# Paired low-rank halves, scale chains spread over two engines, fewer waits, a new order and constant products ahead of a hybrid block

### Which function is being tuned?

```python
# x: (4, 512, 512)
x = x + attn_a(layernorm(x));  x = x + ffn(layernorm(x))
x = x + attn_b(layernorm(x));  x = x + ffn(layernorm(x))

def attn_a(x):                       # H 512, 16 heads, DK = DV = 16, rank 64
    delta = shift_by_one_token(x) - x
    lr  = tanh((x + delta * mu_x) @ Wx1).reshape(b, t, 5, 64)      # "low rank"
    mus = einsum('btnr,hnr->btnh', lr, Wx2) + x_bias               # "mix"
    mr, mw, mk, mv, mg = (mus[:, :, i] for i in range(5))
    r, k, v = ((x + delta * m) @ W for m, W in ((mr, Wr), (mk, Wk), (mv, Wv)))
    w = tanh((x + delta * mw) @ Ww_a) @ Ww_b + bw
    g = tanh((x + delta * mg) @ Wg_a) @ Wg_b + bg
    for each token: o = r . (S + bonus * k v);  S = exp(-exp(w)) * S + k v
    return (head_norm(o) * silu(g)) @ Wo
def attn_b(x):                       # 8 heads of 64, rotary q and k
    s = (q @ k.T) * decay;  ret = group_norm(s @ v)                # over a head's 64 channels and all tokens
    return (mish(x @ wg.T) * ret) @ wo.T
def ffn(x):
    xn = (x - mean) * rsqrt(var + 1e-5) * gamma + beta
    return xn @ clip(round(w / (mean(abs(w)) + 1e-5)), -1, 1).T + bias
```

### What was edited?

- The third low-rank product (rank 64, used by g) is made in two halves, even chunks in rows 0 to 63 of the bank and odd chunks in rows 64 to 127, with 64 weight columns each. ACT copies the upper half out, DVE adds the lower one, and ACT takes two tanh of the sum.
- The scales of a layer norm were five or six steps on POOL. Now DVE makes the guarded variance in one step, POOL its power of -1/2, and DVE the shift in one step. The mean from row sums moves from POOL to DVE.
- In row 0 the token-shift product (xm from delta, mu and xn) is one DVE instruction; it was one on ACT and one on POOL.
- In the last row of the last feed-forward DVE makes the scaled value and ACT only the rounded copy, two chunks at a time; ACT made both. The bank there is free once the value has been made.
- Waits on PE that an earlier wait of the same engine covers are dropped.
- Sixteen products of a constant tile with itself stand at the head of PE's list. Their result is overwritten.
- The lists of all engines stand in a new order.

```diff
-        lr_psum = signal("lr_psum", 3)
+        lr_psum = signal("lr_psum", 4)
+        lr_copied = signal("lr_copied", 1)
+        lrg_ready = signal("lrg_ready", 1)
...
+            def warm_up(times):
+                pe.wait_ge(consts_set, 1)
+                for _ in range(times):
+                    nc.tensor.matmul(scan_sum[:, 0:P], wmean, wmean, start=True, stop=True)
...
+                reader, k = (lrg_ready, 1) if m == 2 else (lr_ready, lr_last[m])
+                dst = front.open(pe, ("lr", m, i), reader, i, k) if 0 in chunks else front.bank(("lr", m, i))
+                if i == 0 and m == lr_order[0]:
                     pe.wait_ge(wx1_loaded, 16)
                 for c in chunks:
-                    pe.wait_ge(xx_ready.sem, xx_ready.at(i, c + 1))
-                    mm = nc.tensor.matmul(dst[0:w, :], WA["wx1"][:, c, m * P:m * P + w], xm[2][:, c, :],
-                                          start=(c == 0), stop=(c == CC - 1))
-                    if c == CC - 1:
+                    if m == lr_order[0]:
+                        pe.wait_ge(xx_ready.sem, xx_ready.at(i, c + 1))
+                    if m < 2:
+                        mm = nc.tensor.matmul(dst[:], WA["wx1"][:, c, m * P:m * P + P], xm[2][:, c, :], start=(c == 0), stop=(c == CC - 1))
+                    else:
+                        mm = nc.tensor.matmul(dst[(LO, UP)[c % 2], :], WA["wx1"][:, c, 2 * P:2 * P + R], xm[2][:, c, :],
+                                              start=(c < 2), stop=(c >= 2))
+                    if c == CC - 1 or (m == 2 and c == CC - 2):
                         mm.then_inc(lr_psum.sem, 1)
...
             def project(s, hf, i, chunks):
...
-                if i == 0:
+                if i == 0 and hf == 0:
...
                 for c in chunks:
-                    pe.wait_ge(xm_ready.sem, xm_ready.at(i, s * CC + c + 1))
+                    if hf == 0:
+                        pe.wait_ge(xm_ready.sem, xm_ready.at(i, s * CC + c + 1))
...
             def unit_transposes(norm, u, k, i):
-                dst = front.open(pe, ("fT", norm, u, k, i), F_hi[norm], i, CC * u + 2 * k + 2)
+                last = (norm, i) == (NF2, B - 1)
+                dst = front.open(pe, ("fT", norm, u, k, i), *((F_val[norm], i, CC * u + 2 * k + 2) if last else (F_hi[norm], i, CC * u + 2 * k + 2)))
...
+            warm_up(16)
...
-                if i == 0 and c == 0:
-                    act.wait_ge(vecs_loaded, 16)
-                if i:
-                    act.wait_ge(proj_psum.sem, proj_psum.at(i - 1, proj_no[MG, 0]))
+                act.wait_ge(proj_psum.sem, proj_psum.at(i - 1, proj_no[MG, 0]))
                 act.wait_ge(delta_ready.sem, delta_ready.at(i, c + 1))
                 activation(xm[2][:, c, :], delta[:, c, :], ACT.Identity, xs_ready, scale=V["mu"][:, c:c + 1])
 
 
-            def low_rank(m, i):
-                src = front.bank(("lr", m, i))
+            def copy_low_rank(i):
+                act.wait_ge(lr_psum.sem, lr_psum.at(i, 4))
+                activation(lr[LO, 4, :], front.bank(("lr", 2, i))[UP, :], ACT.Copy, lr_copied)
+
+            def low_rank(m, e, i):
+                if m == 2:
+                    act.wait_ge(lrg_ready.sem, lrg_ready.at(i, 1))
+                    for to in (UP, LO):
+                        activation(lr[to, 4, :], lr[LO, 4, :], ACT.Tanh, lr_ready)
+                    return
                 act.wait_ge(lr_psum.sem, lr_psum.at(i, lr_order.index(m) + 1))
-                if m == lr_order[0] and i:
+                if m == lr_order[0] and e == 0 and i:
                     act.wait_ge(mus_psum.sem, mus_psum.at(i - 1, 5 * CC))
-                for e in range(2 if m < 2 else 1):
-                    for to in (LO, UP):
-                        activation(lr[to, 2 * m + e, :], src[(LO, UP)[e], :], ACT.Tanh, lr_ready)
+                for to in (LO, UP):
+                    activation(lr[to, 2 * m + e, :], front.bank(("lr", m, i))[(LO, UP)[e], :], ACT.Tanh, lr_ready)
...
+            def unit_high(u, k):
+                i, cs = B - 1, slice(2 * k, 2 * k + 2)
+                if k == 0:
+                    before = unit_before(NF2, i, u)
+                    if u:
+                        act.wait_ge(g_psum.sem, g_psum.at(i, CC))
+                        act.wait_ge(v_psum.sem, v_psum.at(i, TT))
+                        act.wait_ge(qk_psum.sem, qk_psum.at(i, 2 * PAIRS))
+                    else:
+                        act.wait_ge(before[0].out_psum.sem, before[0].out_psum.at(before[1], 2 * before[2] + 2))
+                act.wait_ge(F_val[NF2].sem, F_val[NF2].at(i, CC * u + 2 * k + 2))
+                nc.scalar.activation(split_of(NF2, i, u)[0][:, cs, 0:T // 2], f_val[:, cs, :], ACT.Copy).then_inc(F_hi[NF2].sem, 2)
...
+            def row_mean(norm, i):
+                dve.wait_ge(norm.sum_ready.sem, norm.sum_ready.at(i - norm.first, TT))
+                before = norm_before(norm, i)
+                if before:
+                    dve.wait_ge(before[0].xh_ready.sem, before[0].xh_ready.at(before[1], TT))
+                nc.vector.tensor_scalar(sc[:, 1, :], mv[:, :, 0], -1.0 / H, None, ALU.mult).then_inc(norm.mean_ready.sem, 1)
+
+
+            def ln_variance(norm, i, half=None):
+                at = slice(0, TT) if half is None else slice(2 * half, 2 * half + 2)
+                before = norm_before(norm, i)
+                if before and not half:
+                    dve.wait_ge(before[0].xh_ready.sem, before[0].xh_ready.at(before[1], TT))
+                dve.wait_ge(norm.mv_ready.sem, norm.mv_ready.at(i, at.stop))
+                part = 1.0 / H if (norm, i) in by_sums else 1.0
+                by, plus = (part * (1.0 + EPS), EPS * EPS) if norm.double else (part, EPS)
+                nc.vector.tensor_scalar(sc[:, 0, at], mv[:, at, 1], by, plus, ALU.mult, ALU.add).then_inc(norm.guarded.sem, 1)
+
+
+            def ln_shift(norm, i, half=None):
+                at = slice(0, TT) if half is None else slice(2 * half, 2 * half + 2)
+                dve.wait_ge(norm.rooted.sem, norm.rooted.at(i, at.stop // 2))
+                mean, by = (sc[:, 1, at], 1.0) if (norm, i) in by_sums else (mv[:, at, 0], -1.0)
+                done = norm.scale if half is None else norm.half_scale
+                nc.vector.scalar_tensor_tensor(sc[:, 3, at], mean, by, sc[:, 2, at], ALU.mult, ALU.mult).then_inc(done.sem, 1)
...
+            def shift(c, i):
+                if c == 0:
+                    dve.wait_ge(vecs_loaded, 16)
+                dve.wait_ge(delta_ready.sem, delta_ready.at(i, c + 1))
+                stt(xm[2][:, c, :], delta[:, c, :], V["mu"][:, c:c + 1], xnT[:, c, 1:T + 1], ALU.mult, ALU.add, xx_ready)
+
+
+            def add_low_rank(i):
+                bank = front.bank(("lr", 2, i))
+                dve.wait_ge(lr_copied.sem, lr_copied.at(i, 1))
+                tensor_tensor(lr[LO, 4, :], bank[LO, :], lr[LO, 4, :], ALU.add, lrg_ready)
...
+            def unit_value(u, c):
+                norm, i, k = NF2, B - 1, c // 2
+                src = front.bank(("fT", norm, u, k, i))[:, (c % 2) * T // 2:(c % 2 + 1) * T // 2]
+                if c % 2 == 0:
+                    before = unit_before(norm, i, u)
+                    dve.wait_ge(norm.xT_psum.sem, norm.xT_psum.at(i, 2 * u + k + 1))
+                    dve.wait_ge(F_lo[before[0]].sem, F_lo[before[0]].at(before[1], 2 * before[2] + k + 1))
+                nc.vector.tensor_scalar(f_val[:, c, :], src, V["gamma"][:, c:c + 1], V["beta"][:, c:c + 1], ALU.mult, ALU.add)\
+                    .then_inc(F_val[norm].sem, 1)
...
-                pool.wait_ge(mhalf_set, 7)
-
-            def row_mean(norm, i):
-                pool.wait_ge(norm.sum_ready.sem, norm.sum_ready.at(i - norm.first, TT))
-                before = norm_before(norm, i)
-                if before:
-                    pool.wait_ge(before[0].xh_ready.sem, before[0].xh_ready.at(before[1], TT))
-                tensor_tensor(sc[:, 1, :], mv[:, :, 0], minus_part[:], ALU.mult, norm.mean_ready)
-
-            def scales(norm, i, at, signal_step, row, shift_signal, sums):
-                k = 0
-
-                def step(*args):
-                    nonlocal k
-                    k += 1
-                    tensor_tensor(*args, signal_step)
-                    pool.wait_ge(signal_step.sem, signal_step.at(row, k))
-
-                mean, var = mv[:, at, 0], mv[:, at, 1]
-                a, nm, s, shift = (sc[:, n, at] for n in range(4))
-                pool.wait_ge(norm.mv_ready.sem, norm.mv_ready.at(i, at.stop))
-                if sums:
-                    step(a, var, part[:, at], ALU.mult)
-                    var = a
-                else:
-                    step(nm, mean, minus4[:, at], ALU.mult)
-                if norm.double:
-                    step(a, var, var_scale[:, at], ALU.mult)
-                    step(a, a, var_shift[:, at], ALU.add)
-                else:
-                    step(a, var, eps4[:, at], ALU.add)
```

(68 more changed lines are left out.)

665 lines of the change are left out of this document (319 added, 346 removed).

### Where does the old version spend its time?

One profiled execution on the slowest core, in us unless ns is written; L12 is line 12 of the kernel. 1 busy time (PEld: TensorE's weight loads), 2 busy tenths in 40 slices (PEclk: granted clock), 3 DMA queues, 4 the chain that ended last, 5 costly groups with the idle time before them and its releaser, 6 DMA issues. The chain is left out here.

```text
span 814.3 us, 9499 instructions
## 1 busy us (share of the span) xinstructions
PE 771.6 (95%) x3122; PEld 400.6 (49%) x3122; DVE 518.5 (64%) x779; ACT 362.5 (45%) x662; POOL 548.8 (67%) x688
## 2 busy tenths in 40 slices
PE   4799999999999999999589999999999999999995
PEld 2233333333333333443257766676666666676654
DVE  1157899998999999999536355533662545434551
ACT  4616522862185505856653535043612345134414
POOL 5366989988987988999743684245822665235844
PEclk9899999999999999999889999999999999999998
DMA  9301000000000000110140000000020000100002
GB/s 347 140 1 53 1 1 0 1 1 1 1 0 1 0 1 1 60 45 27 52 162 1 14 14 27 1 0 14 14 78 2 13 14 20 59 0 15 13 1 103
DMA packets 10927, 26.39 MB, mean 32 GB/s; under 512 B 1153, under 2 KB 2049, under 8 KB 10497
## 3 DMA queue, kind: packets, MB, share of 16 engines
q1 hardware_dynamic: 10880, 25.80, 9.0%
HBM read 21.60 MB, written 4.19 MB: 32 GB/s over the span
## 5 line engine op out<-in xcount | busy, mean ns | idle before, releaser
L1274 POOL TENSOR_TENSOR St<-St,rT 128x512 f32<-128x512 f32 x128 | 149.4, 1188 | 14.3 <-DVE St L1082 11.9
L1082 DVE TENSOR_TENSOR_SCAN St<-dT,bank 128x512 f32<-128x512 f32 x128 | 152.7, 1210 | 5.8 <-PE bank L498 3.4
L1274 POOL TENSOR_TENSOR xm<-xm,xnT 128x512 f32<-128x512 f32 x96 | 112.8, 1191 | 25.8 <-DVE xm L1017 23.7
L752 ACT ACTIVATE AT<-bank,c_shrink 128x512 f32<-128x512 f32 (+3 forms) x128 | 59.6, 532 | 107.8 <-PE bank L599 107.8
L752 ACT ACTIVATE xh<-x,sc 128x512 f32<-128x512 f32 x88 | 67.1, 786 | 74.4 <-POOL sc L1274 73.9
L1274 POOL TENSOR_TENSOR AT<-AT,c_causal 128x128 f32<-128x128 f32 x128 | 65.4, 533 | 49.5 <-ACT AT L752 48.5
L1014 DVE TENSOR_TENSOR x<-bank,x 128x512 f32<-128x512 f32 x64 | 43.8, 685 | 73.1 <-PE bank L543 43.1
L1014 DVE TENSOR_TENSOR bank<-bank,kT 128x512 f32<-128x512 f32 x128 | 84.7, 684 | 6.5 <-PE bank L485 6.3
L1017 DVE SCALAR_TENSOR_TENSOR xm<-bank,vecs,delta 128x512 f32<-128x512 f32 x80 | 57.2, 741 | 47.2 <-PE bank L435 47.1
L485 PE MATMUL bank<-vT,c_sel_row 32*128 32x512 f32 x256 | 62.0, 640 | 1.8 <-DVE St L1082 1.8
L624 PE MATMUL bank<-wo_b,retT 128*128 128x512 f32 x128 | 57.3, 597 | 0.0
(11 more groups left out here) (157 smaller groups left out, 1550.5 us busy)
## 6 DMA issues: line engine op xcount, KB each, us to landing
grow_of<-c_in_grow SPq DMA_DIRECT2D x14, 256.0 KB, 3.0
x<-x_in SPq DMA_DIRECT2D x3, 1024.0 KB, 11.6
out<-x SPq DMA_DIRECT2D x3, 1024.0 KB, 5.0
w_wx<-w_in_wx SPq DMA_DIRECT2D x1, 1280.0 KB, 7.5
x<-x_in SPq DMA_DIRECT2D x2, 512.0 KB, 3.9
x<-w_in_wq SPq DMA_DIRECT2D x1, 1024.0 KB, 13.2
mish<-w_in_q_b SPq DMA_DIRECT2D x2, 512.0 KB, 3.7
mish<-w_in_k_b SPq DMA_DIRECT2D x2, 512.0 KB, 3.6
```

The lines of the kernel that those rows point to most:

```text
L752: nc.scalar.activation(dst, src, func, **kw).then_inc(sig.sem, 1)
L1082: nc.vector.tensor_tensor_scan(St[:, m % RING, 1:T + 1], dT[turn_of(i, m // DV)][:], vb.bank(("vb", m, i))[:], 0.0, ALU.mult, ALU.add)\
L1274: nc.gpsimd.tensor_tensor(dst, a, b, op).then_inc(sig.sem, 1)
```

### How long did it take before?

| item | value |
| --- | --- |
| median of 3 runs | 817.57 us (816.41 to 820.55) |
| profiled execution, time | 816.18 us |
| profiled execution, span | 814.3 us |
| mean granted TensorE clock | 0.983 |
| PE busy | 771.6 us, 95% |
| POOL busy | 548.8 us, 67% |
| DVE busy | 518.5 us, 64% |
| ACT busy | 362.5 us, 45% |
| DMA | 26.39 MB, mean 32 GB/s |

### What did the forecast say?

The prediction took TensorE to bound the kernel nearly everywhere, with DVE and POOL close behind in the recurrence. Its terms summed as 817.6 - 6 - 4 - 3 - 2 = 802.6 us, given as 803 us, range 793 to 813.

### Did it help?

The kernel now needs 1.1% less time.

| kernel | median, us | runs | ratio to before, 95% interval |
| --- | --- | --- | --- |
| before | 817.4 (815.5 to 820.6) | 6 | |
| after | 809.4 (807.5 to 812.3) | 6 | 0.9893 (0.9865 to 0.9920) |

The medians are 8.0 us apart, 1.0%. The six executions after ran at mean granted clocks of 0.970 to 0.978: the two longest (812.3 and 812.0 us) at 0.970 both, the shortest (807.5 us) at 0.978. The profiled one took 812.0 us with a span of 810.2 us, near the upper end of the six. The profiled one of before took 816.2 us at 0.983, near the lower end of its own. So the two traces are 4.1 us apart where the medians are 8.0, and a difference of 2 us between them is near the scatter.

What follows compares the result with a forecast made beforehand.

Steps and rivals of the forecast that it cites:

- the strongest way to the other side: Recurrence: some 6 us more DVE work, or row-by-row scan waits lowering the clock, ends near 825 us; slower by over 0.5%: 0.05.
- Pairing, forecast 6 of 9 us: Third low-rank product: pairing halves makes 16.6 us about 7.5, saving 9 us of TensorE; 6 counted, as DVE has little slack.
- Start, forecast 4 us: Row 0: one DVE instruction per token-shift product ends them about 3 us earlier, and part of the clock returns; 4 us.
- End, forecast 3 us: Last row: value on DVE and a shorter scale chain end TensorE's 4.90 us idle 2 to 3 us earlier; 3 counted.
- Order, forecast 2 us: Near 360 to 400 us, TensorE idle 7 us of 40 at clock 0.91: new order's effect unreadable from diff; 2 us counted.

### Why was the prediction right in time and direction, and wrong in two terms?

The prediction was 803 us with a range of 793 to 813, and 809.4 us lies in it. That is partly luck: of the 15 us that it added up, about half came, and an order counted too low stood in for a start and an end counted too high.

**The main cause.** Two things made the measured 8.0 us. The third low-rank product costs TensorE 9.7 us where it cost 16.6; with it whole again in the otherwise unchanged kernel after, the time was 815.1 us (ratio to before 0.9963 for 0.9893), so it is worth 5.7 us (3.0 to 8.4). And the new order with the old parts put back took 814.2 us, ratio 0.9945 (0.9923 to 0.9966), worth 4.5 us. The dropped waits stayed dropped there and ACT's copy of the third low-rank result stayed in, and no run separates these two from the order. The two add up to 10.2 us, and the whole change has 8.7 us by its ratio of 0.9893 (on 818 us). So the other parts together cost 1.5 us, with an uncertainty of 2.3 us, which is nothing measurable.

```profile
L432 PE MATMUL bank<-xm,w_wx 128*64 128x512 f32 x32 | 9.7, 726 | 0.0
```

This row of the kernel after is the pairing's gain: the same 32 instructions of 64 weight columns, 16.6 us before. On this the Trainium skill, "TensorEngine Tiling (Array Packing)", section "When to Use Tiling", says that a weight side of 64 columns allows two tiles side by side, and the table in its section "Theoretical Speedup" gives up to twice the speed. The trace agrees in kind: it shows 1.7 times.

**The order was a condition and was not seen as one.** The prediction added the terms up, and called the order worth 2 us that could not be read. The pairing alone in the old order took 818.4 us, ratio 0.9999. All the parts in the old order took 836.6 us, ratio 1.0220. The same pairing that gains 5.7 us in the new lists gains nothing in the old. The result goes over ACT and DVE before the next product can read it, and TensorE waited 4.6 us for DVE's sum there, 2.9 us more in all than without the pairing; half clock behind such a wait cost some 1.6 us more. The other 2.3 us of the 6.8 that the pairing saved there are open. So the strongest way to the other side, as it was put (DVE with more work makes the rest wait), did exist as soon as the order was left as it was: with all parts in the old order TensorE waited 7.6 us for DVE from 20 to 330 us, and in the kernel before not at all. It is not the whole loss of 18 us. Over a third of that arose behind the recurrence, and its causes stay open.

**Pairing, forecast 6 of 9 us: 5.7.** The work saved was 6.9 us and not 9, since the pairs came to 303 ns per instruction and not to the 236 ns of the projection that the estimate rests on (9.7 us by 32, 15.1 by 64). The prediction took off a third because DVE has little slack. Of the 6.1 us of work between the kernel after and the same with the product whole, 5.7 came through; the interval of 3.0 to 8.4 allows a third, too, so it can't be called too large. The 6 us came out right with too large a saving and perhaps too large a discount, which is luck in part.

**Start, forecast 4 us: at most 2.5 in the trace, nothing in the medians.** The shift products end by 17.5 us instead of 20.4, as forecast, and the tanh behind them starts at 19.4 instead of 25.6 us, the first scan at 67.2 instead of 69.7. These rows of the kernel after show it:

```profile
12.53 4.98 DVE L1052 SCALAR_TENSOR_TENSOR xm<-delta,vecs,xnT 128x512 f32<-128x512 f32 x4 [4.15 <-POOL delta L1368]
...
19.43 2.44 ACT L771 ACTIVATE lr<-bank 64x512 f32<-64x512 f32 x4 [5.71 <-PE bank L430]
```

The earlier tanh needs ACT's new list. With start and end alone changed in the old lists it started at 25.6 us as before, behind four row sums that wait for a transfer; with the new order and the old parts it started at 21.5.

Of these 6.2 us the first scan keeps 2.5, and the trace shows where about two more went. In the new order DVE's list has a reduction, the sum of the feed-forward weights' absolute values, in front of its first read of a mix product. It stood at 47.7 us before. Now it waits until 25.6 us for the weights to land:

```profile
22.76 1.13 PE L446 MATMUL bank<-lr,w_wx 64*128 64x512 f32 x4
...
25.57 2.29 DVE L1063 TENSOR_REDUCE wabs<-x 128x1 f32<-128x2048 f32 x1 [8.06 <-DMA x<-w_in_wq]
...
27.78 1.40 DVE L1052 SCALAR_TENSOR_TENSOR xm<-bank,vecs,delta 128x512 f32<-128x512 f32 x2
...
28.62 2.08 PE L446 MATMUL bank<-lr,w_wx 64*128 64x512 f32 x4 [4.74 <-issue]
```

The first mix product is done at 23.9 us, DVE reads its two banks from 27.8 us on, and TensorE, idle for 4.7 us, goes on just behind the first read, at 28.6. The next mix needs that bank and the end of ACT's second group of tanh, which came at 26.3 us already. So the reduction costs some 2.1 us of the 4.7, an estimate from these times; no run moved it.

The clock was not given back: it is 0.83 from 20 to 40 us in both kernels. The constant products are worth nothing that can be measured: without them the kernel after took 809.5 us, ratio 0.9899, and with them alone the kernel before took 819.2, ratio 1.0004. They do lift the clock, and it falls again before there is long work:

```profile
1.05 6.72 PE L403 MATMUL bank<-St 128*128 128x128 f32 x32 [1.05 <-DVE St L1058]
...
9.56 0.33 PE L417 MATMUL bank<-ident,xh 128*128 128x128 f32 x1 [0.38 <-ACT xh L771]
10.27 2.82 PE L417 MATMUL bank<-ident,xh 128*128 128x128 f32 x13 [0.38 <-ACT xh L771]
```

The 32 constant instructions take 210 ns each. The single transposes behind them, which wait for ACT, take 0.33 us for the 0.48 us of before. The thirteen that follow are at 217 ns each, in a stretch from 10 to 20 us whose granted clock is 0.66, 6.8 us of it at half. The Trainium skill, "TensorE: Matmul & The Clock Gate", section "What's actually happening", has half rate as the resting state, which activity lifts. By that page the trace agrees: slow at the start, faster behind 6.7 us of products, slow again after 3 us of short ones with gaps.

**End, forecast 3 us: 2.9 in the trace, unseen in the medians.** The forecast had ACT done with the last two tiles at 797.64 us; that is where ACT began, and TensorE went on at 799.33. Behind the last retention product the kernel after needs 21.5 us for 24.4, and the new order with the old parts needs 25.1. The last transposes start at 795.3 us rather than 799.3, and POOL makes both last low parts with only one bias addition still behind them:

```profile
795.29 2.57 PE L544 MATMUL bank<-ident,xh 128*128 128x128 f32 x12 [2.48 <-DVE x L1049]
...
801.31 1.29 POOL L1368 TENSOR_TENSOR loT<-f_val,hiT 128x512 fp32r<-128x512 f32 x1 [0.73 <-ACT hiT L924]
802.29 0.40 PE L556 MATMUL bank<-wq,hiT 128*128 128x512 f32 x1
802.56 1.29 POOL L1368 TENSOR_TENSOR x<-x,bias_all 128x512 f32<-128x512 f32 x1
```

With start and end changed in the old lists this stretch took 23.4 us, and its low parts stood behind three bias additions of 3.78 us. Yet start and end together show in no median: with them, the new scale steps and the constant products the new order took 815.1 us (pairing undone), and without them all 814.2. The traces show some 2 us at the start and 3 at the end, and what takes them away in the median is open. One reading is that the sum, scale and shift steps on DVE cost as much; DVE is busy 39.0 to 39.7 us of 40 from 240 to 360 us after, and 36.9 to 38.3 before (36.8 to 39.6 with the new order and the old parts). Another is the clock, which falls at other places in each execution: the ten with the pairing undone had a median of 0.974, and the seven with the old parts one of 0.979, which is 8 us less at half clock; the constant products, which only the first of the two has, are part of that difference. No run here separates them.

**Order, forecast 2 us: 4.5.** The 2 us were counted for the stretch from 360 to 400 us, and there the trace shows no gain. Scan 16 of row 3 starts 11.5 us earlier after than before, 8.2 us with the new order and the old parts, and by the end of the last retention product the leads are 1.2 us and none. TensorE runs some 16 us of that stretch at half clock, for some 7 before, with nearly the same idle time (6.7 for 7.2 us). If TensorE were busy throughout, the 9 us more at half clock would cost 4.5 us of work; this is an estimate from the two clocks of the stretch. The new order with the old parts has the same 0.80 there, but one kernel with the old order has 0.83, so the order is not shown to be the cause. Where the 4.5 us of the medians arise is open.

So the sum of 802.6 us was 6.8 too low. Start and end were counted at 7 us, and the medians show nothing for them (a cost of 1.5 us, within 2.3 of error), while the order was worth 2.5 us more than was forecast. That makes 6 of the 6.8 us.

### What carries over to other kernels?

Where several engines run fixed lists against each other, a part that is quicker by itself is worth what the list lets through: here three parts were worth 0.0% one by one in the old lists, and together cost 2.2%. Before counting a shorter chain, look at what stands in front of the next reader in its own engine's list, and at what waits if the new step comes late: here one reduction that waited for a weight transfer stood in front of the first mix's reader, and took some 2 us of a lead of 6 (estimated). A long wait in a list is not yet a cost; look whether the next instruction could have started without it. Work taken off the busiest engine came through nearly in full here (5.7 of 6.1 us), once the new hand-over had room.

### What did the runs show that was not expected?

The recorded clock misses TensorE's slow start: 1.00 stands beside transposes of 234 ns, and 0.50 to 0.66 beside ones of 217 ns; 129 ns were measured at full clock and 243 at half. So a granted clock below 1.00 early on can mean that the engine had been lifted, not that it was held back.

The time of an execution goes with its clock. Of the kernel after it was 812.3 us at 0.970 and 807.5 us at 0.978, and of the kernel before 820.9 and 821.4 us at 0.973, 815.8 to 816.4 us at 0.983. So one profiled execution says little about a kernel's clock. The new order by itself had no lower one: the median of its seven executions with the old parts was 0.979, for 0.977 of before. The four kernels with constant products had medians of 0.970 to 0.975, the five without 0.976 to 0.979, and part of that is the half clock recorded in the first 20 us (6.8 us after, which is 0.004 of the mean), where TensorE without them is about as slow at a recorded 1.00.
